# An attention kernel's front in finer pieces, with dummy products in its waits and a new order of the steps

### What does this kernel compute?

```python
h = group_norm(x, gn_w, gn_b)                        # 32 groups
q, k, v = (conv1x1(h, w, b) for w, b in ((wq, bq), (wk, bk), (wv, bv)))
w = softmax(einsum('bcq,bck->bqk', q, k) / sqrt(C), axis=-1)
x = x + conv1x1(einsum('bqk,bck->bcq', w, v), wo, bo)
```

```python
att = einsum('bcn,bdn->bcd', x, x)
feat_e = einsum('bcd,bdn->bcn', softmax(max(att) - att), x)
att_s = softmax(einsum('bkn,bkm->bnm', conv1x1(x, wb, bb), conv1x1(x, wc, bc)))
feat_p = einsum('bcm,bnm->bcn', conv1x1(x, wd, bd), att_s)
out = (beta * feat_e + x) + (alpha * feat_p + x)
```

### Which lines change?

A is evicted in two halves (new layout of its PSUM tile), and a step GA computes the first 128 columns of G.0.0 with an eviction of its own; G.0.0 computes the other 384. S0.0.0 waits for these pieces one by one. The bound of the normalised input (`hb`) moves from VectorE to ScalarE, and `hs` goes ahead of the statistics' second half. The epsilon and the offset of the statistics are prepared ahead of the values they wait for. B goes to the PSUM tile `sum_ps` in place of a score tile. The bounds and scales of x (`bnd`, MX, `sF`) are made once for batch 0 and once for batches 1 to 3. `bn.3` moves behind the first score tiles. The dummy products have two widths (WM 512, WS 128 columns) and start without waiting for the constants; those directly ahead of G.0.0 and S0.0.0 are gone. The lists of all engines have new orders throughout. Cut to its core:

```diff
-    WMx6 VT WMx6 MEAN.0 BG WMx2 VAR.0 WMx2 HX WO WMx2 AH TG A B WMx5 G.0.0 W WMx6 S0.0.0 S0.0.1 SV S0.0.2 S0.0.3 G.0.1 V.0.1 MEAN.1 V.0.0 VAR.1 S0.0.4
-    S0.0.5 S0.0.6 S0.0.7 O0.0.0x2 MX.0 O0.0.0x3 G.1.0 O0.0.0x3 S0.1.0 S0.1.1 S0.1.2 S0.1.3 O0.0.1x8 G.1.1 V.1.0
...
+    WMx3 WSx4 VT WMx3 WSx1 HX WMx3 WSx3 MEAN.0 WMx4 VAR.0 BG TG WO AH A B GA G.0.0 W SV S0.0.0 S0.0.1 S0.0.2 S0.0.3
+    G.0.1 V.0.0 V.0.1 MEAN.1 S0.0.4 VAR.1 S0.0.5 S0.0.6 S0.0.7 MX.0 O0.0.0x5 G.1.0 O0.0.0x3 S0.1.0 S0.1.1 S0.1.2
...
-    wqA bb wkA qb x0h.0.0 hWO x0h.0.1 x0h.1.0 hA x0h.1.1 cB hG.0.0 hW1 exp0.0.0 exp0.0.1 a0.0.0 hB exp0.0.2 hG.0.1
...
+    hb wkA bb wqA qb x0h.0.0 hWO x0h.0.1 hA x0h.1.0 cB hGA hG.0.0 hW1 x0h.1.1 exp0.0.0 exp0.0.1 hB a0.0.0 exp0.0.2
...
-    bn.0.0 bn.0.1 hb spread.0 gvar.0 hs st1.0 x0n.0.0 x0n.1.0 gs x0n.1.1 x0l.0.0 lA x0l.0.1 bn.1 gb bn.2 lG.0.0 aB
-    bn.3 max0.0.0 hw cb max0.0.1 r0.0.0 lS max0.0.2 lB max0.0.3 b0.0.0 r0.0.1 lG.0.1 r0.0.2 spread.1 lV.0.1 b0.0.1
-    gvar.1 lV.0.0 b0.0.2 r0.0.3 max0.0.4 b0.0.3 st1.1 max0.0.5 r0.0.4 lW xn.1.0 r0.0.5 bnd.0 xn.1.1 max0.0.6 b0.0.4
...
+    warm ones bn.0.0 bn.0.1 hs spread.0 off.0 gvar.0 kb st1.0 x0n.1.1 x0n.0.0 gs x0n.0.1 hw lA gb x0n.1.0 aB lGA
+    bn.1 bn.2 x0l.1.1 lG.0.0 lS max0.0.0 cb max0.0.1 lU max0.0.2 r0.0.0 lB r0.0.1 max0.0.3 b0.0.0 r0.0.2 bn.3
+    lG.0.1 r0.0.3 lV.0.0 spread.1 b0.0.1 lV.0.1 max0.0.4 b0.0.2 b0.0.3 bnd.0 off.1 gvar.1 max0.0.5 st1.1 r0.0.4 lW
+    xn.1.0 sF.0 xn.1.1 r0.0.5 max0.0.6 max0.0.7 b0.0.4 xn.2.0 lG.1.0 r0.0.6 bnd.1 r0.0.7 b0.0.5 b0.0.6 b0.0.7
...
-    rstd.0 x0n.0.1 x0l.1.1 x0l.1.0 rstd.1 xnl.1.0 xnl.1.1 x1l.0.0 x1l.0.1 xnl.2.0 xnl.2.1 x1l.1.0 x1l.1.1 xnl.3.0
...
+    rstd.0 x0l.0.0 x0l.0.1 x0l.1.0 rstd.1 xnl.1.0 xnl.1.1 x1l.0.0 x1l.0.1 xnl.2.0 xnl.2.1 x1l.1.0 x1l.1.1 xnl.3.0
...
-                                   scale=block0[:, A_SCALE:A_SCALE + 1]).then_inc(score_staged[s], 1)
+                    for m in range(CH):
+                        last = act.activation(a_w[0][:, :, cols(m)],
+                                              ps[:, m * QC:m * QC + C].rearrange("p (k c) -> p k c", c=P), ACT.Copy,
+                                              scale=block0[:, A_SCALE:A_SCALE + 1])
+                        last.then_inc(score_staged[s] if m else a_high, 1)
...
+                elif name == "hGA":
+
+                    act.wait_ge(g_bias_made, 1)
+                    act.wait_ge(first_g_full, 1)
+                    s, used, _ = SCORE["GA"]
+                    ps = score_ps[s]
+                    high(g_h[:, 0, 0:P], ps[:, 0:P], vecs[:, G_BIAS, 0:1]).then_inc(first_g_high, 1)
+                    full("GA")
+                    high(g_h[:, 1, 0:P], ps[:, QC:QC + P], vecs[:, G_BIAS, 1:2]).then_inc(score_staged[s], 1)
...
-                link(dve.tensor_reduce(variance, ps[:, 0:count * RUNS].rearrange("p (k r) -> p k r", r=RUNS), AX.X, ALU.add))
-                return dve.tensor_scalar(stat[:, GVAR, GROUPED[g], :], stat[:, VARIANCE, GROUPED[g], :], EPS, None, ALU.add)
+                s, ps = wait_full(f"VAR.{g}")
+                gvar = stat[:, GVAR, GROUPED[g], :].rearrange("p b m -> p (b m)")
+                dve.tensor_reduce(gvar, ps[:, 0:count * RUNS].rearrange("p (k r) -> p k r", r=RUNS), AX.X, ALU.add)\
+                    .then_inc(score_done[s], 1)
...
-            def h_bound():
-
-                s, ps = wait_full("VT")
-                dve.tensor_copy(vecs[:, GN_W:GN_W + 2, :], ps[:, 0:2 * CH].rearrange("p (v m) -> p v m", m=CH))\
-                    .then_inc(score_done[s], 1)
-                dve.wait_ge(score_done[s], SCORE["VT"][1] + 1)
-                link(magnitude(x_bound[:, 0:2, 0, :], vecs[:, GN_W:GN_W + 2, :]))
-                link(dve.scalar_tensor_tensor(vecs[:, H_BOUND, :], x_bound[:, 0, 0, :], DEVIATION, x_bound[:, 1, 0, :],
-                                              ALU.mult, ALU.add))
-                link(dve.tensor_reduce(x_max[:, 0:1], vecs[:, H_BOUND, :], AX.X, ALU.max))
+            def unit_rows():
                 dve.wait_ge(consts_made, 7)
-                dve.tensor_scalar(ones_r[:, :], ones[:, :], 1.0, None, ALU.mult)
-                dve.tensor_scalar(x_diag[:, 0, :], ident[:, :], x_max[:, 0:1], None, ALU.mult).then_inc(h_diag_made, 1)
+                dve.tensor_scalar(ones_r[:, :], ones[:, :], 1.0, None, ALU.mult).then_inc(ones_made, 1)
...
-            def x_bounds():
...
+            def x_bounds(g):
+
+
+                b = GROUPED[g]
+                count = b.stop - b.start
...
-            def x_scales():
-                s, ps = wait_full("MX.0")
+            def x_scales(g):
+                b = GROUPED[g]
+                count = b.stop - b.start
+                s, ps = wait_full(f"MX.{g}")
...
+                elif name == "lGA":
+                    s, used, _ = SCORE["GA"]
+                    for m in range(CH):
+                        if m:
+                            staged("GA")
+                        else:
+                            dve.wait_ge(first_g_high, 1)
+                        low(g_l[:, m, 0:P], score_ps[s][:, m * QC:m * QC + P], g_h[:, m, 0:P], vecs[:, G_BIAS, m:m + 1])\
+                            .then_inc(score_done[s] if m else first_g_made, 1)
                 elif name == "lG":
                     s, ps = staged(step[1:])
-                    for m in range(CH):
-                        last = low(g_l[:, m, :], ps[:, cols(m, QC)], g_h[:, m, :], vecs[:, G_BIAS, m:m + 1])
+                    first = P if n == [0, 0] else 0
+                    for m in range(CH):
+                        last = low(g_l[:, m, first:QC], ps[:, m * QC + first:(m + 1) * QC], g_h[:, m, first:QC],
+                                   vecs[:, G_BIAS, m:m + 1])
                     last.then_inc(score_done[s], 1)
                 elif name == "lV":
...
+            def first_g(use):
+
+                pe.wait_ge(xn0_split[0], CH)
+                s, ps = enter(use)
+                for m in range(CH):
+                    if m:
+                        done("AH")
+                    else:
+                        pe.wait_ge(a_made, 1)
+                    for k in range(CH):
+                        last = product(ps[:, m * QC:m * QC + P], both(a_w, every, k, cols(m)), both(xn_p, every, k, slice(0, P)),
+                                       k == 0, k == CH - 1)
+                    last.then_inc(score_full[s] if m else first_g_full, 1)
+
...
-                done(f"G.{b}.{j // QT}")
-                xn_ready(b)
+                first = (b, j) == (0, 0)
+                if first:
+                    pe.wait_ge(first_g_made, 1)
+                    pe.wait_ge(xn0_split[0], CH)
+                else:
+                    done(f"G.{b}.{j // QT}")
+                    xn_ready(b)
                 s, ps = enter(use)
                 for n in range(2):
+                    if first and n:
+                        pe.wait_ge(xn0_split[n], CH)
                     for k in range(CH):
+                        if first and k and n == 0:
+                            done("GA")
                         last = product(ps[:, cols(n, QC)], both(g_p, every, k, cols(j % QT)),
                                        both(xn_p, every, k, cols(n, QC)), k == 0, k == CH - 1)
                 last.then_inc(score_full[s], 1)
@@ -1280,11 +1377,10 @@
...
-            pe.wait_ge(consts_made, 7)
-            def warm(count):
+            def warm(count, width):
 
                 for _ in range(count):
-                    pe.matmul(score_ps[SLOTS - 1][:, QC:2 * QC], heat[:, 0:P], heat[:, :], start=True, stop=True)
+                    pe.matmul(score_ps[SLOTS - 1][:, QC:QC + width], heat[:, 0:P], heat[:, 0:width], start=True, stop=True)
```

More of the change, by code:

```diff
@@ L36 @@
[L36 to L40, removed]
@@ L336, in _ @@
             load_x(2)
-            for use in ("AH", "B"):
-                s, used, _ = SCORE[use]
-                sp.wait_ge(score_full[s], used + 1)
+            s, used, _ = SCORE["AH"]
+            sp.wait_ge(score_full[s], used + 1)
+            sp.wait_ge(b_full, 1)
             sp.wait_ge(wot_turned, 1)
@@ L654, in spread @@
                 gmean = stat[:, GMEAN, GROUPED[g], :].rearrange("p b m -> p (b m)")
+                within = spread_sb[:, 0:count * RUNS]
+                dve.wait_ge(bn_made, GROUPED[g].stop)
+                dve.tensor_scalar(within, bn_parts[g][:, :, 2], RUNS / N, EPS, ALU.mult, ALU.add)
+                s, ps = wait_full(f"MEAN.{g}")
                 link(dve.tensor_reduce(gmean, ps[:, 0:count * RUNS].rearrange("p (k r) -> p k r", r=RUNS), AX.X, ALU.add))
@@ L658, in spread @@
                 link(dve.tensor_tensor(square[:, 0:count, :], diff[:, 0:count, :], diff[:, 0:count, :], ALU.mult))
-                return dve.scalar_tensor_tensor(spread_sb[:, 0:count * RUNS], bn_parts[g][:, :, 2], RUNS / N,
-                                                square[:, 0:count, :].rearrange("p k r -> p (k r)"), ALU.mult, ALU.add)
-            def group_var(ps, g):
```

(50 more changed lines are left out.)

289 lines of the change are left out of this document (168 added, 121 removed).

### Where does the old version spend its time?

The page is one execution under the profiler, slowest core; times in us unless marked ns, Lnnn a source line. Parts: engine busy times, 40 slices in busy tenths (PEclk is TensorE's granted clock), DMA queues, the critical chain, the costliest instruction groups (busy, mean ns, idle before and its releaser), DMA issues.

```text
span 398.5 us, 5718 instructions
## 1 busy us (share of the span) xinstructions
PE 385.1 (97%) x2046; PEld 199.1 (50%) x2046; DVE 295.0 (74%) x507; ACT 264.3 (66%) x401; POOL 47.3 (12%) x45
## 2 busy tenths in 40 slices
PE   7799999999999999999999999999999989999995
PEld 3455644446454544454565444454454544555444
DVE  5999997765897977558898858365769794989611
ACT  3436876777698765588696768448667687866700
POOL 2400131202000800100000300411000300000013
PEclk9999999999999999999999999999999999999999
DMA  7800637279036475652564527579345397275845
GB/s 244 317 2 0 136 77 158 54 165 154 0 81 158 94 156 113 115 105 53 131 136 106 132 54 158 129 136 191 52 97 114 98 213 163 59 151 125 179 123 184
DMA packets 159203, 48.93 MB, mean 123 GB/s; under 512 B 155940, under 2 KB 156904, under 8 KB 159176
## 3 DMA queue, kind: packets, MB, share of 16 engines
q1 hardware_dynamic: 157776, 44.51, 50.9%
q0 software_dynamic: 1248, 4.06, 2.9%
q10 hardware_dynamic: 152, 0.00, 0.0%
HBM read 5.58 MB, written 4.19 MB: 25 GB/s over the span
## 4 chain that ended last, share of the span: by engine, by line
PE 80%; DVE 10%; ACT 5%; issue 2%; POOL 1%; DMA 1%; SPq 0%; POOLq 0%; DVEq 0%; ACTq 0%
PE sum_ps L1045 13%; PE sum_ps L1047 13%; PE sum_ps L1046 13%; PE score_ps L1045 11%; PE score_ps L1047 10%; PE score_ps L1046 10%; PE score_ps L1180 3%; PE score_ps L1208 2%; DVE negmax L843 2%; DVE pieces L639 2%; PE score_ps L1287 1%; ACT exps L472 1%; DVE bn_raw L874 1%; DMA et<-e_parts 1%; PE score_ps L1194 1%
## 5 line engine op out<-in xcount | busy, mean ns | idle before, releaser
L639 DVE SCALAR_TENSOR_TENSOR pieces<-exps,recip,pieces 128x1024 f16<-128x1024 f32 x64 | 89.5, 1409 | 6.2 <-ACT pieces L484 5.9
L843 DVE TENSOR_REDUCE negmax<-score_ps 128x1 f32<-128x1024 f32 x64 | 77.8, 1216 | 15.0 <-PE score_ps L1180 8.2
L484 ACT ACTIVATE pieces<-exps,recip 128x1024 f16<-128x1024 f32 x64 | 72.1, 1138 | 17.5 <-DVE recip L851 14.2
L472 ACT ACTIVATE exps<-score_ps,negmax_s,block 128x1024 f32<-128x1024 f32 x32 | 38.3, 1198 | 22.9 <-DVE negmax_s L844 21.5
L472 ACT ACTIVATE exps<-score_ps,negmax_s,scales 128x1024 f32<-128x1024 f32 x32 | 38.3, 1198 | 18.8 <-DVE negmax_s L844 12.5
L1045 PE MATMUL score_ps<-xn_h,g_h 128*128 128x512 f16 x128 | 48.5, 379 | 0.3 <-DVE g_l L636 0.3
L1045 PE MATMUL sum_ps<-land,v_h 128*128 128x512 f16 x128 | 48.5, 379 | 0.0
L1047 PE MATMUL score_ps<-xn_h,g_l 128*128 128x512 f16 x128 | 48.5, 379 | 0.0
L1046 PE MATMUL score_ps<-xn_l,g_h 128*128 128x512 f16 x128 | 48.5, 379 | 0.0
L1047 PE MATMUL sum_ps<-land,v_l 128*128 128x512 f16 x128 | 48.5, 379 | 0.0
L1046 PE MATMUL sum_ps<-land,v_h 128*128 128x512 f16 x128 | 48.5, 379 | 0.0
(11 more groups left out here) (240 smaller groups left out, 688.6 us busy)
## 6 DMA issues: line engine op xcount, KB each, us to landing
x<-in_x_dram SPq DMA_DIRECT2D x8, 512.0 KB, 4.6
out_dram<-x POOLq DMA_DIRECT2D x15, 256.0 KB, 2.8
land<-pieces SPq DMA_TRANSPOSE x64, 3.8
x<-in_L_conv_wk_dram SPq DMA_DIRECT2D x1, 256.0 KB, 4.8
x<-in_L_conv_wq_dram SPq DMA_DIRECT2D x1, 256.0 KB, 5.1
x<-in_L_conv_wo_dram SPq DMA_DIRECT2D x1, 256.0 KB, 5.4
x<-in_L_conv_wv_dram SPq DMA_DIRECT2D x1, 256.0 KB, 5.7
land<-in_L_conv_wd_dram SPq DMA_DIRECT2D x1, 256.0 KB, 5.8
```

The lines of the kernel that those rows point to most:

```text
L472: act.activation(exps[:, n % DEPTH, :], score_ps[s][:, :], ACT.Exp, bias=negmax_s[:, at], scale=unit_of(use), accum_out=rowsum[:, at]).the ...
L484: act.activation(pieces[:, n % DEPTH, 0, :], exps[:, n % DEPTH, :], ACT.Copy, scale=recip[:, n % RING:n % RING + 1]).then_inc(high_piece, 1)
L639: return dve.scalar_tensor_tensor(dst, src, scale, high_part, ALU.mult, ALU.subtract)
L843: link(dve.tensor_reduce(negmax[:, at], ps[:, :], AX.X, ALU.max, negate=True))
```

### How long did it take before?

| | |
|---|---|
| median of 3 runs | 398.58 us (398.42 to 400.48) |
| profiled execution, its own time | 400.23 us |
| profiled execution, span in the profile | 398.5 us |
| TensorE busy | 385.1 us, 97% of the span |
| VectorE busy | 295.0 us, 74% |
| ScalarE busy | 264.3 us, 66% |
| GpSimd busy | 47.3 us, 12% |
| granted TensorE clock | 1.00 throughout |
| TensorE's share of the chain that ended last | 80% |

### What was expected?

TensorE was taken to bound the kernel from its first score product on. Earlier start 2.4, first normalisation 0.5, new order 0.7, less 0.8 for VectorE, made 2.8 us: 395.8 us, between 393.0 and 398.6.

### What happened to the run time?

New time over old: 1.0047, so close to no change.

| | before | changed |
|---|---|---|
| median of 20 runs | 398.97 us (398.18 to 400.48) | 401.24 us (398.98 to 403.64) |
| ratio to before | | 1.0047 (95% interval 1.0029 to 1.0065) |
| profiled execution: its time, its span | 400.23, 398.5 us | 403.64, 401.8 us |
| last product of TensorE ends | 394.2 us | 395.3 us |
| from there to the end of the span | 4.3 us | 6.5 us |

The change made the kernel slower by 0.47%, 1.9 us (2.3 us by the medians); a gain of 2.8 us was forecast. The changed kernel's runs also lie wider apart, over 4.7 us, and the profiled execution is the slowest of them. Its granted clock, averaged over the whole span, is also the lowest of the 20: 0.982, against a median of 0.994. So its profile shows the fall of the clock that follows at its largest. The profiled execution of the kernel before, too, lies above its median.

A forecast was written before the change was run, and what follows sets the result against it.

The forecast's parts named there:

- TensorE's step of 0.22 us per product: TensorE's score products from S0.0.0 on: a nearly fixed row, started 0.22 us apart.
- The start: First score tiles on TensorE: S0.0.1 at 25.2 us instead of 26.68, weight bounds in the wait; 1.5 + 0.9 = 2.4 us.
- the weight bounds: SV on TensorE, before behind S0.0.1: now runs in the wait, so S0.0.2 gains 0.9 us.
- a faster front: First normalisation: bounds moved to ScalarE and shorter statistics bring it perhaps 0.5 us forward.
- a busy VectorE: VectorE, busy 37.7 of 40 us from 20 to 60: two rounds of bounds and scales cost 0.8 us.
- The later orders: TensorE's 2.5 us wait for the transposed attention: the new order may close part, 0.7 us gained.
- The strongest way to the other side: Saturated VectorE cannot feed earlier scores, new orders open one or two 2 us waits: 400.6 us; slower had 0.08.

### Why was the prediction wrong?

The forecast was 395.8 us, from 393.0 to 398.6, faster with a chance of 0.67; measured were 401.24 us against 398.97, a ratio of 1.0047 (1.0029 to 1.0065). The slowdown has two main causes, costs that the change itself brings and that the forecast left out: TensorE's clock falls where dummy products were taken out (about 1.3 of the 1.9 us), and finished stores go out behind the last sums (0.8 to 1.5 us). Without both, the change is worth 0.3 us and not 2.8, because the gain of the front was sized at more than twice what it is and was then lost again.

**The clock was left out.** The change takes away the eleven dummy products in the two waits ahead of G.0.0 and S0.0.0, and the forecast took TensorE's step of 0.22 us per product as given. In the changed kernel's profile TensorE comes out of a stretch of one-column products and a wait of 1.05 us, the granted clock falls to 0.50 at 22.4 us, that is 1.2 GHz in place of 2.4, and stays there until 29.3 us; the first score products start every 0.43 us. With six dummies of 512 columns put back into that wait the kernel took 399.92 us in place of 401.24, the ratio fell from 1.0047 to 1.0013, and the runs lay 0.9 us apart in place of 4.7: 1.3 us. With a shorter tail as well, the same six dummies were worth 1.2 us. The mean clock of the runs was 0.9936 without the dummies and 0.9959 with them (the tail, in which TensorE is idle, included in both), an estimated 0.9 us over 400, so most of the 1.3 us is the clock's. The clock does not fall equally in every execution: the mean of the profiled one, 0.982, is the lowest of 20, with a median of 0.994. That is why the median pays less than half of the 3.1 us by which the two profiles differ at TensorE's last product. The clock is not the whole spread of 399 to 403.6 us, since two of the three slowest runs, of 402.44 and 402.87 us, had 0.997 and 0.998; what slowed them is open. The Trainium skill ("TensorE: Matmul & The Clock Gate", section "HAM oscillation — how this bites in real kernels") says that TensorE's clock can be throttled again in a wait between two bursts of matmuls. This case's trace agrees: the clock went from 1.00 to 0.50 within a wait of 1.05 us behind matmuls of one column. A wait of 1.63 us behind the same matmuls, in the kernel before without those eleven dummies, left it at 1.00 in the profiled run.

**The tail was left out,** the time from TensorE's last product to the end. The forecast summed TensorE's row of products and had no term for the tail, 4.3 us before. The new order of the list of GpSimd, which sends the output, puts seven finished stores behind one that waits for the last sum but one, so nine are issued from 391.2 to 396.0 us, 0.53 us each, past the last product, and the end follows it by 6.5 us. The kernel before with this store order alone took 400.46 us, a ratio of 1.0037 (1.0022 to 1.0052): 1.5 us. The changed kernel with the six dummies and the old store order took 398.33 us against 399.92 with the new one, ratios 0.9993 and 1.0013: 0.8 us by the ratios, whose intervals just overlap.

**The start was sized too well: 1.2 us in place of 2.9.** The forecast had most of the first score tile's first half run under the statistics, S0.0.1 start at 25.2 us, and the weight bounds vanish in the wait; with 0.5 us for a faster front that made 2.9. With the clock whole, the statistics end at 23.9 us and the rest of g_l at 25.5, against 23.6 and 25.2 forecast, so VectorE's side was right. But the weight bounds stand ahead of the first score tile in TensorE's list, and they need a result of ScalarE, which in both profiles is there at 22.7 us; with the clock whole the tile starts at 23.84 us, practically nothing of it runs under the statistics, and S0.0.1 starts at 26.44 in place of 26.68. What is left is the work of the bounds, 0.9 us, and 0.25, that is 1.2 us at S0.0.2. No run put the bounds elsewhere.

**That lead is lost by 62 us.** The forecast took off 0.8 us for a busy VectorE. With the dummies back, TensorE waited 0.83 us until 45.9 us and 0.90 us until 61.9 us, and started G.1.0 at 61.92 us, 0.3 us later than before. The reason given, VectorE's load, is not borne out up to 42 us: with 2.45 us of its work at 37 us left out both waits stayed. Moving one row maximum ahead of the scales of batch 0 closed the second wait, with VectorE's busy time from 42 to 62 us unchanged (18.95 and 18.96 us). The normalisation ahead of that row maximum then ran before GpSimd's work began, in about 0.8 us in place of 2.77. With the stores of the last stretch in a better order this move took the kernel from 396.63 to 395.54 us (ratios 0.9943 and 0.9915, whose intervals just overlap). Whether less work between 42 and 62 us would have closed the second wait too was not tried. Moving another step for the first wait closed it and opened one of 0.8 us at 49 us.

**The later orders were about right in size.** 0.7 us were counted, for a shorter wait for the transposed attention. The later orders alone, on the front of before, took the kernel to a ratio of 0.9984 (0.9972 to 0.9997), 0.6 us less, and the wait was gone. Some luck is in this: the 2.5 us of that wait, read from one profile, were only 0.6 to 0.8 us in three other profiled runs with the orders of before.

Put together, with clock and stores mended the change is worth 0.3 us (398.33 us, ratio 0.9993, 0.9981 to 1.0004, so no gain is shown), where 2.8 were forecast; the stores add 0.8 us (ratio 1.0013) and the lost clock 1.3 (ratio 1.0047). The strongest way to the other side that the forecast named had 400.6 us, for a saturated VectorE and one or two new waits of 2 us. The measured 401.24 us lies near that by luck: behind the first score tile no wait of TensorE in the changed kernel's profile was longer than 0.9 us, and the time went to other causes.

### What carries over to other kernels?

A dummy product in a wait is a part of the kernel: who moves waits has to look at the granted clock of every stretch again, and at the clock of all runs, not at one profile: here the profiled run had lost the most. Keep finished stores out from behind one that waits: the best place here was the stretch in which the last sums run and nothing is left to transpose, worth 0.7 us on the kernel before and 1.7 to 2.0 us on the changed one; with eight sent while scores were still being transposed the kernel took 1.4 us more than with them at the very end (ratios 1.0081 and 1.0047, whose intervals overlap). And before a gain is summed from one engine's chain, read in the other engines' lists what stands ahead of the step that is to start earlier.

### What did the runs show of the hardware?

- The clock's fall differs from execution to execution of one kernel. The kernel before without the eleven dummies ahead of G.0.0 and S0.0.0 waited 1.63 us ahead of its first score with the clock at 1.00 in the profiled run of 398.28 us (mean 0.998), while its runs of 401.03 and 401.40 us had a mean of 0.990. And dummies do not rule it out: the kernel before with a new store order and all its dummies had the clock at 0.50 from 19.1 to 22.6 us in one profiled run.
- A normalisation of 128x1024 f32 on VectorE took 0.81 us alone and 2.77 us while GpSimd worked on xn_l. The Trainium skill ("GPSIMD Engine Reference", section "1. Specifications") says that GpSimd shares its SBUF interfaces with VectorE, with contention for some kinds of VectorE instruction. The longer time agrees with this; which kind of instruction this one is the trace does not show. Two small ones, of 128x5 and 128x2, took 0.73 and 1.98 us beside GpSimd's xn_l in place of 0.17 and 0.16.
- Each store, most of them of 256 KB, held GpSimd's queue for 0.53 us (nine in 4.80 us), so the last of a row of nine left 4.3 us after the first.
- Transposing DMAs took longer beside stores: with eight stores sent from 318 us the transpositions sent from 316 to 328 us took 8.1 us to land, with two stores 4.4 us (medians of two and three).
